# Where a block of the recurrence's constants is made: between two expert stages, or before the first

## The edit

Two calls on VectorE move from the head of the second pass to the end of the prologue, behind `turns_of_angle`. The last operation of the turn tables raises a new semaphore, on which VectorE waits itself, and for which ScalarE waits ahead of each expert stage.

```diff
@@ scalar, ahead of the expert tiles
                 act_e.wait_ge(s_tab, f + 1)
+                act_e.wait_ge(s_turn, 1)
                 expert_tiles(act_e, f, tile)
@@ turn_tables, in the loop over the doublings
-                    link(V.scalar_tensor_tensor(stab[:, n:2 * n], stab[:, 0:n], c_n, rot[1][:, 0:n],
-                                                ALU.mult, ALU.add))
+                    ins = V.scalar_tensor_tensor(stab[:, n:2 * n], stab[:, 0:n], c_n, rot[1][:, 0:n],
+                                                 ALU.mult, ALU.add)
+                    if 2 * n < NC:
+                        link(ins)
+                ins.then_inc(s_turn, 1)
+                dve.wait_ge(s_turn, 1)
@@ vector, the prologue
             magnitudes()
             turns_of_angle()
+            power_matrices()
+            turn_tables()
@@ vector, between the stages
                 if f > 0:
-                    power_matrices()
-                    turn_tables()
                     for g in range(2):
                         add_outputs(0, g)
```

More of the change, by code:

```diff
@@ L217, in macaron_block @@
         s_bpow = sem("s_bpow")
+        s_turn = sem("s_turn")
         s_btr = sem("s_btr")
```

## What the kernel has to compute

```python
# x: (4, 1024, 128); 8 experts, hidden 512, top 2
x = x + 0.5 * ffn(layernorm(x))    # mixture of experts
x = x + lru(layernorm(x))          # complex linear recurrence along the sequence
x = x + 0.5 * ffn(layernorm(x))    # mixture of experts, the same weights

def lru(u):
    Lambda = exp(-exp(nu_log) + 1j * exp(theta_log))
    B_norm = (B_re + 1j * B_im) * exp(gamma_log)[:, None]
    Bu = einsum('ph,blh->blp', B_norm, u)
    # xs[t] = Lambda * xs[t-1] + Bu[t]
    return einsum('hp,blp->blh', C_re + 1j * C_im, xs).real + D * u
```

## The kernel as it stood

| what | us |
|---|---|
| median of 3 runs | 658.36 (658.15 to 663.69) |
| the profiled execution's own time | 660.12 |
| its span | 658.1 |
| busy PE, DVE | 454.5, 477.5 |
| busy ACT, POOL | 357.2, 351.2 |

### One profiled run, no edit

One profiled execution on the slowest core, in us unless ns is written; L12 is line 12 of the kernel. 1 busy time (PEld: TensorE's weight loads), 2 busy tenths in 40 slices (PEclk: granted clock), 3 DMA queues, 4 the chain that ended last, 5 costly groups with the idle time before them and its releaser, 6 DMA issues.

```text
span 658.1 us, 17186 instructions
## 1 busy us (share of the span) xinstructions
PE 454.5 (69%) x4888; PEld 417.8 (63%) x4889; DVE 477.5 (73%) x1402; ACT 357.2 (54%) x798; POOL 351.2 (53%) x470
## 2 busy tenths in 40 slices
PE   2533000899999999953598893302999999999920
PEld 1433000799999999943497883301899999999920
DVE  7899960687777877789978988520777778777725
ACT  4755400577777777741316541400677777777720
POOL 1377775155656566654500477774256666556640
PEclk9999999999999999996597897555999999999985
DMA  6144521122212222104200011131122222222128
GB/s 212 51 146 148 177 88 51 47 58 63 61 51 61 65 61 57 51 5 146 110 1 1 22 53 50 53 125 57 48 51 61 57 64 61 61 63 57 38 70 315
DMA packets 42104, 49.68 MB, mean 75 GB/s; under 512 B 19457, under 2 KB 32272, under 8 KB 42068
## 3 DMA queue, kind: packets, MB, share of 16 engines
q1 hardware_dynamic: 32980, 32.30, 16.4%
q0 software_dynamic: 9088, 16.94, 7.8%
HBM read 27.47 MB, written 23.24 MB: 77 GB/s over the span
## 4 chain that ended last, share of the span: by engine, by line
PE 39%; POOL 20%; DVE 16%; issue 12%; ACT 9%; DMA 4%; SPq 0%; ACTq 0%; DVEq 0%; POOLq 0%
POOL rows L381 19%; PE bank L1154 7%; PE bank L1156 7%; PE bank L1155 7%; ACT acth L532 4%; DVE act L952 4%; PE bank L1172 4%; PE bank L1171 4%; PE bank L1173 3%; ACT xn L456 2%; PE bank L1133 2%; DMA yin<-y 2%; ACT gate L524 2%; PE bank L1121 1%; DVE actl L958 1%
## 5 line engine op out<-in xcount | busy, mean ns | idle before, releaser
L402 POOL DMA_INDIRECT y<-yout,dest x156 | 177.2, 1136 | 152.2 <-ACT yout L542 125.9
L381 POOL DMA_INDIRECT rows<-rows,slot_i x128 | 130.1, 1016 | 106.1 <-DVE slot_i L700 67.6
L524 ACT ACTIVATE gate<-bank,bias 128x256 f32<-128x256 f32 x312 | 138.1, 475 | 79.6 <-PE bank L1156 77.6
L1154 PE MATMUL bank<-xt_t,w1h 128*128 128x256 f16 x624 | 172.2, 276 | 4.0 <-DVE xt_t L945 4.0
L1155 PE MATMUL bank<-xt_t,w1h 128*128 128x256 f16 x624 | 172.0, 276 | 0.0
L1156 PE MATMUL bank<-xt_t,w1l 128*128 128x256 f16 x624 | 172.0, 276 | 0.0
L958 DVE TENSOR_TENSOR actl<-act,acth 128x512 f16<-128x512 f32 x156 | 109.1, 699 | 68.8 <-ACT acth L532 67.1
L952 DVE SCALAR_TENSOR_TENSOR act<-bank,bias,gate 128x256 f32<-128x256 f32 x312 | 141.0, 479 | 11.8 <-ACT gate L524 10.0
L532 ACT CAST acth<-act 128x512 f16<-128x512 f32 x156 | 96.4, 618 | 73.6 <-issue 36.9
L1173 PE MATMUL bank<-w2h,actl 128*128 x624 | 113.8, 219 | 0.0
L1172 PE MATMUL bank<-w2l,acth 128*128 x624 | 113.8, 219 | 0.0
(11 more groups left out here) (201 smaller groups left out, 698.8 us busy)
## 6 DMA issues: line engine op xcount, KB each, us to landing
xt<-rows SPq DMA_DIRECT2D x78, 130.0 KB
yin<-y SPq DMA_DIRECT2D x16, 512.0 KB, 4.6
wst<-in_w_t SPq DMA_DIRECT2D x8, 512.0 KB, 3.6
y<-yout,dest POOLq DMA_INDIRECT x156
rows<-padrow SPq DMA_DIRECT2D x18, 130.0 KB, 2.1
xres<-in_x SPq DMA_DIRECT2D x8, 256.0 KB, 3.6
wst<-in_w_t SPq DMA_DIRECT2D x8, 256.0 KB, 4.0
rows<-rows,slot_i POOLq DMA_INDIRECT x128, 2.3
```

The source lines that it names most:

```text
L381: pool.indirect_dma_start(out=rows_dram[f], out_offset=bass.IndirectOffsetOnAxis(ap=slot_i[:, k, f, g, t:t + 1], axis=0), in_=rows[:, k, g ...
L402: pool.indirect_dma_start(out=y_dram[f], out_offset=bass.IndirectOffsetOnAxis(ap=dest[:, t % STEP, r:r + 1], axis=0), in_=yout[:, t % STEP ...
L524: nc.scalar.activation(gate[:, j, :], up_ps[j][:, 0:SLOT], ACT.Silu, scale=1.0 / WS, bias=bias[:, t % STEP, j:j + 1]).then_inc(s_gate[j], 1)
L1154: T.matmul(o, w1h[:, bass.ds(at, P)], xt_t[:, t % BUFS, 0, :], start=True, stop=False)
```

## Expected

Bounds: GpSimd's scatters and their load in the prologue (cost 0); between the stages VectorE, then the outputs, gaining 4.0 us. Sum: 658.4 - 4.0 = 654.4 us, 8 times in 10 between 652.0 and 659.0 us.

## On the chip

New time over old: 1.0027, so close to no change.

The changed kernel is slightly slower: 661.23 us median (658.95 to 662.88, 42 runs) against 659.10 us for the kernel before (657.23 to 663.69, 42 runs) on the same chips. The ratio is 1.0027, with a 95% interval of 1.0018 to 1.0036, which is 1.2 to 2.4 us more.

A forecast was written before the change was run, and what follows sets the result against it.

The forecast's parts named there:

- The 21.2 us block of constants leaves VectorE's path between the stages: Between the stages, moving powers and turn tables takes 21.2 us off VectorE; estimated at 14.8 us without GpSimd's additions beside them.
- GpSimd's next addition starts at once, so VectorE's addition probably waits for its end: Between the stages, VectorE's first-batch addition waits until 305.0 us, starting near 305.1 instead of 309.1 us.
- VectorE's addition slipping in ahead of GpSimd's: Between the stages, the slower case: six gapless GpSimd additions until about 318 us, normalisation 2 us later, 660.4 us total.
- the operation at 305.30 us: VectorE operation between the stages, taken as example of one that waited for the end of a GpSimd addition.
- What follows moves along: After VectorE's addition: statistics run undelayed beside GpSimd, third batch's load still reaches GpSimd 4.8 us later; 4.0 us gain kept.
- In the prologue: cost 0: Before the first expert stage, the block ends near 110 us, 5 us before VectorE or the scratch is needed: cost 0.

## Review

### Why the prediction was wrong

The forecast was 654.4 us, 4.0 us faster, with the time 8 times in 10 between 652.0 and 659.0 us; measured were 661.23 us, 1.2 to 2.4 us slower than before. The main cause of the miss: between the stages VectorE's small operations and GpSimd's additions exclude each other, and the earlier start put VectorE's scale (the row of 14 small dependent operations that makes what the first batch is normalised with) beside those additions. In the changed kernel it takes 13.1 us, five of its 0.17 us operations taking 2.2 to 2.3 us each. With GpSimd's additions held back until it was done it took 2.7 us. With all those sums moved to VectorE the whole kernel fell to 0.992 of the time before, 7 us below the changed kernel; but the kernel before fell to the same 0.992 by the same move. So these two runs show what the exclusion costs either kernel, and the traces, not the times, show how the change came to gain nothing from its earlier start. Up to the first products with the recurrence's states, 4.0 us of gain were forecast and 0.8 us of loss measured; the prologue added 0.8 to 1.0 us.

**The 21.2 us block of constants leaves VectorE's path between the stages: right, but it is not 21.2 us of path.** With no addition on GpSimd the same block took 14.8 us, as the forecast had estimated. In the kernel before, the first pair of outputs was summed on GpSimd by 302.67 us, when 14.8 us of the block's time had passed. So that kernel hid the block's work behind the outputs' way back, and its last 6 us were not work but waiting for GpSimd's additions. Those waits have to be taken somewhere. In the old place tables were held up; in the new order it is the chain that everything follows.

**"GpSimd's next addition starts at once, so VectorE's addition probably waits for its end": this step failed.** It was read from one merged row, two additions of GpSimd in 4.88 us, which hides a gap of 0.15 us in which GpSimd waited for the second pair. That the gap was so short was an accident of the load: in the four other traces in which GpSimd takes the second pair next it waited 0.63 to 1.05 us. In the changed kernel it was 1.01 us, and VectorE's addition went in at 303.36 us, 0.03 us after the first pair's sum. By that 0.03 us the gap of 0.15 us would have let it in as well, which is an estimate and was not run. With it the load of the third batch, 4.9 us behind it, also came earlier and closed GpSimd's pause of 7.5 us. The forecast had named just this, VectorE's addition slipping in ahead of GpSimd's, as the way to end slower, and the numbers of that way fit: additions until 319.0 us (318 foretold) and the normalisation 2.5 us later than before (2 foretold), 0.9 us of which came with the load from the stage before. It deserved the larger chance. That its 2.0 us also come near the 1.8 us measured for the whole kernel is in part luck: between the stages 0.8 us were left at the first products with the states, and the prologue's cost, which it left out, made up for the rest.

Two smaller readings were off. The first scale has 14 small operations, not 15. And the operation at 305.30 us was no example of one that starts when an addition ends: an operation that is held shows as a long one, and that one was itself held by the next addition (2.41 us).

**"What follows moves along": it did not hold either.** Even where the first scale was freed and ended at 309.3 us, 8 us earlier than in the kernel before, the first products with the recurrence's states started only 0.8 us earlier than before, and the kernel was no faster. VectorE makes the second batch's scale, and then the recurrence, in program order, and the additions that the first scale escaped stretched the second. In the four traces in which the last additions come late they end at 324.1 to 326.0 us, and the second scale 1.2 to 2.0 us behind them. That second bound could have been read from the kernel before, where the second scale ended at 326.7 us and the recurrence began at 329.38 us.

**"In the prologue: cost 0" failed by 0.8 to 1.0 us.** VectorE's idle time was ample (5.76 us remain), but it was the wrong thing to ask. The path there is GpSimd's scatters, and a row of 14 back-to-back VectorE operations of 128x128 held one of them for 0.84 us. All five traces with this row in the prologue show one scatter near 102 us of 1.53 to 1.80 us, where the kernel before has 0.96 us; with a wait between the operations none of these last 16 scatters exceeds 1.07 us. In its old place the row can do the same: with the sums moved to VectorE and the block left there, it held the last scatter of the outputs for 1.3 us.

**The account of the loss.** Prologue: 0.8 to 1.0 us. Between the stages, from the issue of the first load of outputs (295.21 us before, 296.10 us after) to the first product with the recurrence's states:

```profile
335.22 4.05 PE L1121 MATMUL bank<-c_pow,states 128*128 128x128 f32 x32
```

```profile
336.67 4.06 PE L1127 MATMUL bank<-c_pow,states 128*128 128x128 f32 x32 [0.60 <-DVE states L909]
```

it is 40.0 us before (39.5 us with the block in both places) and 40.6 us after (40.5 us with gaps in the powers), 0.8 us more on average. Together that is 1.7 us. The stretch from those products to the second stage's first scatter was 0.5 us shorter in the changed order, which is not explained and leaves 1.2 us, at the lower end of the 1.2 to 2.4 us measured. This division rests on one or two profiles of each kind and the times do not confirm it: with the block in both places, and the old order between the stages, the kernel took 0 to 3.2 us more than before, which holds the prologue's cost alone as well as the whole loss. The 2.5 us by which the normalisation started later shrank on the way to 1.5 us, of which 0.9 us had been there since the load was issued: TensorE's products behind it took 5.53 us at a mean granted clock of 0.66 of full speed, where the profiled execution of before had 6.61 us at 0.55. Both means lie between the clock's two levels, 1.2 and 2.4 GHz, and TensorE had stood idle for 26.7 and 17.7 us ahead of the transposes that lead to these products. Which of such differences belong to the order and which to the single execution stays open.

### What to carry to other kernels

Before work is taken off an engine, ask what that work was shielding: here it soaked up waits for another engine's additions, and once gone, the critical chain took them. Where VectorE and GpSimd both work from SBUF (the on-chip memory that holds the tiles), plan their overlap as mutual exclusion unless a trace shows otherwise, as it did here for the statistics, and keep GpSimd's long additions away from a chain of small dependent operations: each can cost one whole operation of the other engine. Idle time on the engine that takes over the work does not make it free; look also at which neighbour is on the path there.

### What the runs showed of the hardware

A small VectorE operation (128x8, 0.17 us) took 2.19 to 2.34 us when a GpSimd addition of 128x1024 (2.34 us) was running, and ended with it; the statistics operations (1.64 us for eight) and their aggregation were not touched. The Trainium skill, page "SBUF — State Buffer", section "Who interferes with whom", states that the two engines arbitrate for one port pair by an exclusive lock held for a whole instruction, and that the loser blocks fully. The trace agrees, for a TENSOR_SCALAR with one tensor input (2.25 us) as for a TENSOR_TENSOR with two (2.19 us).

The other way round, a scatter issued by GpSimd ended 0.83 us after the end of the VectorE operations that it met: VectorE's row of powers ended at 102.99 us and the scatter at 103.82 us; with the block in both places at 103.58 and 104.41 us; with the addition held back at 102.97 and 103.80 us; with the block in its old place and the sums on VectorE, for a scatter of the outputs, at 295.61 and 296.46 us. The same page of the Trainium skill, in its box on DMAs issued from GpSimd, puts such a delay down to operations in a two-port mode, and its section "Who interferes with whom" infers that a `tensor_tensor` does not hold up the writing of descriptors. For these scatters, which also read their slot numbers from an on-chip tile, the measurement decides otherwise: a 128x1024 TENSOR_TENSOR from 46.27 to 47.49 us in the kernel before stretched the scatter of 46.99 us to 1.33 us, again 0.83 us past its end. Yet the scatters of 99.47 and 100.73 us ran beside the same row of powers in 0.96 and 0.98 us, so not every meeting blocks, and why is open.
